# Interleaving the query and key rows of an attention group over the partitions, and spreading the first group's loads

## The edit

The slot of row `d` of part-slot `s` moves from row `16 s + d` to row `6 d + s`, for queries and keys alike, so that each load writes every sixth of the 96 rows. The products are the same, summed in another order of rows. The loads of the first group are no longer issued together at tile 10 but one at each of the tiles 10 to 22; the later groups' 13 loads are still issued together.

```diff
+LOADS = 2 * len(SLOT_Q) + 1
+LOAD = 16 * LOADS
-def load_operands(sp, parts_dram, v_dram, b, r, q, k, v, loaded):
-    for a, (dst, slots) in enumerate(((q, SLOT_Q), (k, SLOT_K))):
-        for slot, part in enumerate(slots):
-            src = parts_dram[:, a, part].rearrange("(b c) (d g h) t -> b g d c (h t)", c=TPB, g=NG, h=GH)[b, r]
-            sp.dma_start(dst[slot * HD:(slot + 1) * HD], src).then_inc(loaded, 16)
-    src = v_dram[:, r].rearrange("(b c) p n -> b p c n", c=TPB)[b]
-    sp.dma_start(v[:, 0:NB * V_ROW].rearrange("p (c n) -> p c n", c=TPB), src).then_inc(loaded, 16)
+def load_operand(sp, i, parts_dram, v_dram, b, r, q, k, v, loaded):
+    if i < 2 * len(SLOT_Q):
+        a, slot = divmod(i, len(SLOT_Q))
+        dst, part = (q, k)[a], (SLOT_Q, SLOT_K)[a][slot]
+        src = parts_dram[:, a, part].rearrange("(b c) (d g h) t -> b g d c (h t)", c=TPB, g=NG, h=GH)[b, r]
+        sp.dma_start(dst[slot:KS:len(SLOT_Q)], src).then_inc(loaded, 16)
+    else:
+        src = v_dram[:, r].rearrange("(b c) p n -> b p c n", c=TPB)[b]
+        sp.dma_start(v[:, 0:NB * V_ROW].rearrange("p (c n) -> p c n", c=TPB), src).then_inc(loaded, 16)
...
-                load_operands(sp, parts_dram, v_dram, 0, 0, *first_in)
+            if FIRST_GROUP_AT <= t < FIRST_GROUP_AT + LOADS:
+                load_operand(sp, t - FIRST_GROUP_AT, parts_dram, v_dram, 0, 0, *first_in)
...
-            load_operands(sp, parts_dram, v_dram, b, r, q_st[r], k_st[r], v_st[r], operands_loaded[r])
+            for i in range(LOADS):
+                load_operand(sp, i, parts_dram, v_dram, b, r, q_st[r], k_st[r], v_st[r], operands_loaded[r])
```

More of the change, by code:

```diff
@@ L52 @@
 KM = KS + PARTS
-LOAD = 16 * (2 * len(SLOT_Q) + 1)
+LOADS = 2 * len(SLOT_Q) + 1
+LOAD = 16 * LOADS
 BLK = 256
```

## The program it belongs to

```python
xn = _layernorm(x)
q, k, v = (split_heads(xn @ W) for W in (W_q, W_k, W_v))   # 16 heads of 16
q, k = _apply_rope(q, cos, sin), _apply_rope(k, cos, sin)
scores = where(causal, -inf, q @ k.T)
ctx = softmax(scores / sqrt(16)) @ v
s = merge_heads(ctx) @ W_o
h = leaky(xn @ w_fc) ** 2                                  # 8 experts, one is chosen
g = silu(sum over e of onehot[e] * (h[e] @ w_proj[e]))
out = x + s * g
```

## Baseline

| | before |
|---|---|
| median of 3 runs | 2454.95 us (2451.7 to 2455.42) |
| profiled execution | 2453.28 us, span 2451.5 us |
| PE, DVE, ACT, POOL busy | 93%, 82%, 73%, 43% of the span |
| PE by 40 slices, in tenths | 7979994994999999999999999999999999899787 |
| DVE by 40 slices | 7979988898998988999988989989889996354444 |
| granted TensorE clock by slices | 9989995999999999999999999999999999999999 |
| DMA engines busy by slices | 6898987677765565665655655656656551797998 |
| DMA GB/s, slices 0 to 5 | 214 288 273 286 294 271 |
| waits for the DMA of `q_st<-max_T`, PE | 3.7 us in all, 3 times |

### Profiler output for the unedited kernel

How to read it: one execution, slowest core, us unless ns; L and a number is a source line. 1 busy time by engine, 2 the same in 40 slices (tenths; PEclk the granted TensorE clock), 3 DMA queues, 4 the chain that set the end, 5 groups by cost and what they waited for, 6 DMA issues and landing times. The chain is left out here.

```text
span 2451.5 us, 96050 instructions
## 1 busy us (share of the span) xinstructions
PE 2291.6 (93%) x38509; PEld 1359.8 (55%) x38509; DVE 2011.2 (82%) x5739; ACT 1789.7 (73%) x4319; POOL 1049.5 (43%) x1252
## 2 busy tenths in 40 slices
PE   7979994999999999999999999999999999899787
PEld 6767771544554445554444545444454454688676
DVE  7979988898998988999988989989889996354444
ACT  6767771888888888888887888888888888555111
POOL 6979995222233333333333333333233333222666
PEclk9989995999999999999999999999999999999999
DMA  6898987677765565665655655656656551797998
GB/s 214 288 273 286 294 271 162 159 164 165 165 117 100 112 117 93 117 113 106 114 103 137 115 107 109 120 98 113 114 100 110 112 103 29 235 318 262 308 334 269
DMA packets 302572, 406.28 MB, mean 166 GB/s; under 512 B 99248, under 2 KB 233648, under 8 KB 302000
## 3 DMA queue, kind: packets, MB, share of 16 engines
q1 hardware_dynamic: 289840, 366.58, 60.7%
q0 software_dynamic: 12288, 33.57, 5.6%
HBM read 225.46 MB, written 173.02 MB: 163 GB/s over the span
## 5 line engine op out<-in xcount | busy, mean ns | idle before, releaser
L970 DVE CUSTOM_DVE_ANT_0 dump<-ps_rows,mask 128x128 bf16<-128x128 f32 (+7 forms) x2048 | 1471.3, 753 | 164.7 <-issue 139.5
L940 ACT ACTIVATE probs<-ps_cols 128x512 f32<-128x512 f32 (+3 forms) x3072 | 1316.8, 499 | 272.8 <-PE ps_cols L1112 256.0
L1112 PE MATMUL ps_cols<-q_st,k_st 99*32 99x512 bf16 (+3 forms) x12288 | 877.5, 328 | 12.4 <-issue 7.0
L1046 PE MATMUL ps_rows<-k_st,q_st 96*32 96x128 bf16 (+3 forms) x12288 | 828.4, 331 | 26.0 <-issue 9.2
L906 POOL TENSOR_SCALAR_AFFINE_SELECT probs<-probs 128x512 f32<-128x512 f32 x512 | 325.0, 635 | 1064.2 <-ACT probs L940 1060.2
L1088 PE MATMUL ps_ctx<-probs,v_st 128*32 128x512 f32 (+3 forms) x6144 | 639.2, 487 | 6.0 <-issue 4.8
L1112 PEld LDWEIGHTS ps_cols<-q_st,k_st 99*32 99x32 bf16 x12288 | 328.8, 95 | 349.0 <-ACT probs L940 171.7
L1046 PEld LDWEIGHTS ps_rows<-k_st,q_st 96*32 96x32 bf16 x12288 | 296.0, 96 | 387.5 <-DVE row_max L970 233.6
L1088 PEld LDWEIGHTS ps_ctx<-probs,v_st 128*32 128x32 f32 x6144 | 173.4, 110 | 98.2 <-POOL probs L906 15.5
L970 DVE DVE_READ_ACCUMULATOR2_ANT row_max<- 128x1 f32 x2048 | 171.1, 84 | 0.0
L1382 PE MATMUL ps_t<-w_o_sb,cT 128*128 128x256 f32 x512 | 127.8, 407 | 30.5 <-DVE prod L1323 30.5
(11 more groups left out here) (115 smaller groups left out, 2563.5 us busy)
## 6 DMA issues: line engine op xcount, KB each, us to landing
parts_dram<-parts SPq DMA_DIRECT2D x64, 768.0 KB, 4.1
q_st<-parts_dram SPq DMA_DIRECT2D x384, 128.0 KB
k_st<-parts_dram SPq DMA_DIRECT2D x384, 128.0 KB
xs_dram<-zeros SPq DMA_DIRECT2D x36, 512.0 KB, 6.7
xs_sb<-xs_dram SPq DMA_DIRECT2D x72, 256.0 KB, 4.8
g_dram<-g_sb SPq DMA_DIRECT2D x72, 256.0 KB, 3.6
v_dram<-v_sb SPq DMA_DIRECT2D x32, 544.0 KB, 5.0
v_st<-v_dram SPq DMA_DIRECT2D x64, 272.0 KB
```

The source lines that it names most:

```text
L940: nc.scalar.activation(probs[:, k % PB, h, 0:w], ps_cols[(GH * k + h) % CB][:, 0:w], ACT.Exp).then_inc(exp_done, 1)
L970: nc.vector.tensor_tensor_reduce(out=dump[:, done % 2, 0:n], in0=ps_rows[:, 512 * bank:512 * bank + n], in1=mask[:, S - n:S], scale=1.0, s ...
L1046: mm = nc.tensor.matmul(ps_rows[a:a + VW, 512 * (bank + c):512 * (bank + c) + w], q_st[r][0:KS, i // IB, q0 + a:q0 + a + VW], k_st[r][0:KS ...
L1112: mm = nc.tensor.matmul(ps_cols[(GH * k + h) % CB][a:a + VW, 0:w], k_st[r][:, j // IB, k0 + a:k0 + a + VW], q_st[r][:, c, h * 512 + q0 - 5 ...
```

## Measured

New time over old: 0.9819, so faster.

The kernel takes 2409.17 us after the change, the median of 4 runs (2408.75 to 2409.26), against 2455.18 us before beside it. The ratio is 0.9819, with a 95% interval of 0.98 to 0.9837: 46 us less, four and a half times the 10.25 us that were forecast. The profiled span falls by 44.1 us, from 2451.5 to 2407.4 us. Lines of the page after the change: its first line, two engines (busy us, share of the span, instructions), and the queue that carries all the loads and stores (packets, MB, share of 16 engines).

What follows compares the result with a forecast made beforehand. The prediction took PE, DVE and POOL as busy over 10 of 11 us per first-phase tile, and PE as full in the second phase. It summed 2454.95 - 10.75 + 0.5 to about 2444.7 us, range 2439 to 2450.

Steps and rivals of the forecast that it cites:

- The first loads hold up the stores of the first phase, 10.75 us: First phase, tile 10: thirteen loads queued at once delay the stores; two queue turns last 32.77 us instead of 22.02.
- Spread over thirteen tiles the loads hide; 0.5 us is given back: First phase: one load per tile, about 1.1 us, fits the DMA engines' idle 1.3 us; late stores cost 0.5 us in all.
- The rival, that each load delays its tile by 1.1 us: First phase: loads ahead of stores cost 14.3 us for 10.75 saved, ending at 2458.5 us; no chance of its own given.
- Sixteen rows spread over 96 are written faster than sixteen neighbours: Loads, first phase: interleaved rows over 96 partitions should beat the old 133 GB/s; no size given for the speedup.
- Faster loads gain nothing in the second phase: Second phase: loads hide in a ring of four and PE is busy 5.00 of 5 us, so no gain.
- The third phase does not change: Third phase: claimed unchanged, adding nothing to the forecast sum.

## Looking back

### Why the prediction missed

The main cause of the measured outcome, 2409 us in place of 2455, is that PE gets its instructions in time: 32.6 of the 44.1 us by which the profiled span fell. Another 11.2 are the stores of the first phase, as forecast. The kernel's code is one long stream, and PE reads it in packets of 16384 bytes, 256 instructions, on the DMA engines that also carry the loads. Before the change, a group's twelve loads of queries and keys each wrote sixteen neighbouring rows, at 481 ns for a packet of 4096 bytes; they were issued within 6.2 us and done after 13.4. While such loads were under way, 28 instruction packets of the second phase were over 4 us late: they started that long after PE had begun the block before, where a block lasts 5.9 us. PE stood idle 19 times for over 0.4 us (the holes), 21.4 us in all, each time at the end of a block, and went on 1.2 to 1.7 us after the end of an instruction packet. With the rows interleaved a packet of a load takes 159 ns, only one instruction packet comes that late, and one hole is left. With the rows interleaved and nothing else the kernel took 2415 us; with the first loads spread and nothing else it took 2439, where the kernel before took 2454 beside them.

The Trainium skill, Runtime: NRT & Kernel Launch, section Instruction fetch mechanics, says that the instructions come in blocks of 16 KiB, 256 of them, over a DMA queue that the sequencer drives itself, the next page while the current one runs. The traces agree in the packet of 16384 bytes and the period of 256. It calls the cost of a boundary mostly hidden; here it was hidden at most boundaries and cost 21.4 us at 19 of them.

The steps of the prediction, one by one:

- **The first loads hold up the stores of the first phase, 10.75 us.** Right: the second phase's first matmul came 11.2 us sooner (399.9 to 388.7 us), and with the spreading alone 10.2 us sooner. Counted from the first store of the parts, which starts at slightly different times, it is 10.6 and 10.5 us.
- **Spread over thirteen tiles the loads hide; 0.5 us is given back.** Right, and of the 0.5 us, which had no row to rest on, about 0.2 came: the stores still follow each other by 11.0 us while the loads are issued, but for one turn of 11.2 us. The rival, that each load delays its tile by 1.1 us, fell. (Twelve loads of 128 KB and one of 272 are 1.85 MB, not 1.84; nothing hangs on it.)
- **Sixteen rows spread over 96 are written faster than sixteen neighbours.** Right: 159 against 481 ns. The Trainium skill, SBUF — State Buffer, section Door 1: the DMA port swizzle, has sixteen neighbouring rows reach 4 of 16 ports, with 104 GB/s measured at 1 MiB. The trace agrees in kind; the loads before, several queued one behind the other, moved 133 GB/s.
- **Faster loads gain nothing in the second phase, since PE is busy 5.00 of 5 us while they run.** This step failed, and it is nearly the whole miss: it put the gain of the second phase at nothing, and the phase lost 32.6 of its 1687.8 us. It took one window for the phase: the one from 1015 to 1020 us belonged to a group without a hole, while over 1590 us of the phase PE was idle for 27.4. The trace of before showed the rest: the time from group to group, by the loads of the maxima, is 25.27 us at the least and 25.94 in the mean, up to 31.35. The 20 longest of 63 (over 25.9 us) together have 34.8 us above 25.28; after the change there is one such group, with 2.7 us.
- **The third phase does not change.** Right: 363.8 and 363.5 us. That they agree so closely is luck; in the traces of four further kernels with the same third phase it took 356.1 to 361.3 us.

Not all of the 32.6 us is PE idle: the holes of the two traces differ by some 19 us (21.4 and 2.1). But the groups with holes carry nearly all of what is over: before, the 24 of the 63 groups that hold over 0.3 us of PE gaps are together 36.1 us longer than at 25.28 us a group, for 24.6 us of gaps, and the other 39 groups 5.5 us. DVE is idle 3.3 us in a group with such gaps and 2.0 in the others. The longest group, 31.35 us, holds a hole that ends at 1296.67 us, of 1.85 us, and behind it TensorE's granted clock was 0.5, the lower of its two levels (1.2 GHz), for 6.8 us, an estimated 3.4 us lost. What makes up the remaining 8 of the 36.1 us is not shown. Window of before (stretch, length, busy us of PE, PEld, DVE, ACT, POOL, granted clock, DMA share, GB/s):

```profile
1297.00:1300.00 3.00, 2.79 (x33) 1.00 (x32) 1.47 (x4) 1.57 (x3) 2.39 (x3) 0.52 1.05 187
```

What stays open is how the DMA engines order instruction packets against loads. It is not by how busy they are: with 99 MB of copies added to the changed kernel, the engines were as busy as before the change (60.8% of the span) and the second phase only 7.5 us longer. Nor is it the time of a packet alone: those copies' packets took 621 ns, and with the old rows, but the loads issued over 7.3 us and not 6.2, 25 us were gained. What goes with the delay in all these traces is how far the data runs behind its issue. From the last issue of a group to the end of its packets it took 7.3 us before, 5.9 with the loads so stretched, 4.9 for the copies and 2.8 after the change; blocks begun meanwhile waited 2.7, 2.4, 2.3 and 1.0 us in the median for the next instruction packet. That is an order of four, not a proof. Another reading fits too, that some number of a load's packets go ahead each time: before one hole no instruction packet passed for 5.7 us, by an estimate 12 packets of 481 ns on each engine, which at 159 ns would be 1.9 us, and the longest delay among the loads after the change was 2.4. A true pacing of slow loads, over most of a group, was not tried, and a shift of the loads against the blocks was not tested by itself.

### What to carry to other kernels

Loads into sixteen neighbouring rows were slow here (481 ns a packet, against 159), and the price was paid by an engine that did not wait for their data: a long unrolled kernel reads its instructions over the same DMA engines. When an engine is idle and the profile names only "issue", count its instructions between the holes, its sequencer's with them, and look whether the instruction queue had a packet there. And before calling a stage bound by an engine, compare its shortest period with its mean: 25.27 against 25.94 us was 42 us over 63 groups, in plain sight, and the change took back 32 of them.

### What the runs showed of the hardware

- Loads of the same 128 KB were issued slower onto every sixth row than onto neighbours: 0.64 us from one to the next in the median of the second phase, against 0.47 us. The twelve of a group were issued over 8.0 us after the change and 6.2 before, and were done sooner all the same (11.1 against 13.4 us after the first issue).
- One hole was left after the change, at 1266 us, in the group that also loads 2 MB of the experts' weights; the kernel before and the four other kernels run here have one in that group too, of 1.5 to 2.6 us. Timeline of PE after the change:

```profile
1266.32 0.39 PE L1052 MATMUL ps_rows<-k_st,q_st 96*32 96x512 bf16 x4 [2.09 <-issue]
```

- An instruction packet of 16384 bytes took 0.9 us at the least and, before the change, 1.1 us in the median of the second phase and up to 1.9 us. Where PE stood at the end of a block, it went on 1.2 to 1.7 us after the packet was through.
